# Two-layer graph network: the row loads of the first stage move from SyncE's queue to GpSimd's

**Trace summary.** How to read it: one execution, slowest core, us unless ns; L and a number is a source line. 1 busy time by engine, 2 the same in 40 slices (tenths; PEclk the granted TensorE clock), 3 DMA queues, 4 the chain that set the end, 5 groups by cost and what they waited for, 6 DMA issues and landing times.

```text
span 4152.6 us, 87575 instructions
## 1 busy us (share of the span) xinstructions
PE 3955.1 (95%) x21614; PEld 2937.1 (71%) x21614; DVE 2774.5 (67%) x9237; ACT 1690.6 (41%) x4698; POOL 3045.2 (73%) x3154
## 2 busy tenths in 40 slices
PE   6899999999999999999979999999999999999997
PEld 4677777777777777777757777777677777676675
DVE  3566666677776767676746666666676666676675
ACT  4244444444444444444433333333333333333333
POOL 3777777777777777777747777777777777777774
PEclk9899999999999999999979998999998998999988
DMA  8533333333333333333323333333333333333332
GB/s 269 157 88 93 88 93 89 91 89 91 90 92 92 88 93 88 93 90 91 90 64 87 91 92 90 93 89 93 93 89 93 90 92 89 93 92 90 92 90 67
DMA packets 388406, 396.95 MB, mean 96 GB/s; under 512 B 187200, under 2 KB 320960, under 8 KB 388352
## 3 DMA queue, kind: packets, MB, share of 16 engines
q0 software_dynamic: 150528, 257.10, 25.5%
q1 hardware_dynamic: 220976, 112.64, 10.8%
q10 hardware_dynamic: 16848, 26.60, 1.7%
HBM read 331.60 MB, written 64.43 MB: 95 GB/s over the span
## 4 chain that ended last, share of the span: by engine, by line
PE 57%; POOL 25%; issue 11%; DMA 3%; DVE 2%; ACT 1%; POOLq 0%; ACTq 0%; DVEq 0%; SPq 0%
PE bank L798 57%; POOL gath L495 25%; DMA gath<-f,ints 2%; DMA xT<-in_xT 0%; DVE dots L1013 0%; ACT two L773 0%; DVE prod L1027 0%; DVE prod L1021 0%; DMA f<-two 0%; PE bank L820 0%; DVE prod L1024 0%; PE bank L821 0%; DMA ysb<-in_y 0%; DVE stats L1062 0%; ACT xn L597 0%
## 5 line engine op out<-in xcount | busy, mean ns | idle before, releaser
L495 POOL DMA_INDIRECT gath<-f,ints x3136 | 3009.2, 960 | 1002.8 <-issue 964.3
L798 PEld LDWEIGHTS bank<-sel,prod 128*128 128x128 f32 x12544 | 1697.6, 198 | 649.1 <-DVE prod L1027 207.9
L798 PE MATMUL bank<-sel,prod 128*128 128x64 f32 x12544 | 1653.7, 277 | 133.5 <-DVE prod L1027 113.3
L798 PE MATMUL bank<-weights,h 128*128 128x384 f32 x3136 | 1398.6, 529 | 0.0
L1021 DVE TENSOR_TENSOR prod<-bank,gath 128x256 f32<-128x256 f32 x1568 | 663.1, 423 | 725.6 <-PE bank L798 700.1
L798 PEld LDWEIGHTS bank<-weights,h 128*128 128x128 f32 x3136 | 515.9, 197 | 361.8 <-issue 240.9
L674 ACT ACTIVATE zsum<-bank 128x161 f32<-128x161 f32 x392 | 120.0, 306 | 1123.0 <-PE bank L798 1083.1
L1024 DVE TENSOR_TENSOR prod<-bank,gath 128x192 f32<-128x192 f32 x1568 | 544.3, 347 | 0.0
L579 ACT ACTIVATE h<-bank 128x512 f32<-128x512 f32 x588 | 351.2, 597 | 429.3 <-PE bank L798 421.0
L798 PE MATMUL bank<-ea,weights 32*128 32x512 f32 x784 | 452.3, 657 | 8.3 <-DMA ea<-in_ea 4.6
L572 ACT ACTIVATE zA<-bank 64x128 f32<-64x128 f32 x1568 | 427.6, 273 | 23.2
(11 more groups left out here) (82 smaller groups left out, 2817.3 us busy)
## 6 DMA issues: line engine op xcount, KB each, us to landing
gath<-f,ints POOLq DMA_INDIRECT x3136
acc<-zsum SPq DMA_DIRECT2D x392, 80.5 KB
rows_in<-acc SPq DMA_DIRECT2D x98, 161.0 KB, 3.1
ea<-in_ea SPq DMA_DIRECT2D x196, 64.0 KB
xn<-in_x SPq DMA_DIRECT2D x14, 560.0 KB, 4.8
f<-two ACTq DMA_DIRECT2D x14, 560.0 KB, 5.5
base<-base SPq DMA_DIRECT2D x14, 560.0 KB
xT<-base SPq DMA_DIRECT2D x49, 160.0 KB, 3.2
```

Of the source, the lines that this page charges most:

```text
L495: nc.gpsimd.indirect_dma_start(g_out, None, f_dram[l][:, :], bass.IndirectOffsetOnAxis(ap=idx, axis=0)).then_inc(done, 16)
L798: return nc.tensor.matmul(out, lhsT, rhs, start=start, stop=stop)
```

**Starting point.**

| what | value |
|---|---|
| median of 3 runs | 4145.15 us |
| the profiled execution's own time, its span | 4154.4 us, 4152.6 us |
| mean granted TensorE clock | 0.953 of full speed |
| PE busy in the span | 3955.1 us (95%) |
| POOL busy in the span | 3045.2 us (73%) |
| start of the first gather | 103.37 us |
| DMA share, 20 to 40 us | 0.99 |
| DMA share, 40 to 60 us | 0.83 |

**Task.**

```python
x = _layernorm(x + _L0_gnn_ref(x, node_vec1, edge_attr_4, edge_attr_8, ...))
x = _layernorm(x + _L1_gnn_ref(x, node_vec1, src, dst, edge_attr_4, edge_attr_16, ...))

# a layer
sc_s, sc_v = _fctp_scalar_attr(xs, xv, Wsc0, Wsc1, a)    # the node's own part
f_s, f_v = _fctp_scalar_attr(xs, xv, Wl1_0, Wl1_1, a)    # what the edges gather
w = mlp(edge_scalar_attr)                                # weights of each edge
gs, gv = f_s[edge_src], f_v[edge_src]
# products of w, gs, gv and edge_attr, summed by edge_dst, then projected and added to sc
```

**Patch.** The row loads of all 14 chunks are issued by GpSimd instead of SyncE: the first two before its first chunk, and then, after each addition has ended, the load of the chunk two further on into the buffer just read. SyncE no longer waits for GpSimd in this stage.

```diff
@@ load0 (SyncE)
                 sp.dma_start(xT1[:, b], dram["xT1"][:, k, :]).then_inc(n0[f"turned_in{b}"], 16)
                 sp.dma_start(xT2[:, b], dram["xT2"][:, bass.ds((i + b) * QUADS, QUADS), :]).then_inc(n0[f"turned_in{b}"], 16)
-                if reused(i):
-
-                    sp.wait_ge(n0["base"], i + (b - 1))
-                    sp.sem_inc(s["tick"], 1)
-                sp.dma_start(xn[:, b], x_in[:, k, :]).then_inc(n0[f"in{b}"], 16)
@@ GpSimd
+            def load_rows(i, b):
+                pool.dma_start(xn[:, b], x_in[:, chunk_cols(i, b), :]).then_inc(n0[f"in{b}"], 16)
+
             def base_rows(i, b):
 
                 pool.wait_ge(n0[f"in{b}"], i * 8 + 16)
                 pool.wait_ge(n0["made"], i * CH + (b + 1) * CH)
                 pool.wait_ge(n0["quads"], i * QUADS + (b + 1) * QUADS)
                 nc.gpsimd.tensor_tensor(base[:, chunk_cols(i, b), :], two[:, b, 1], xn[:, b], ALU.add).then_inc(n0["base"], 1)
+                if not isinstance(i, int) or i < CHUNKS - 2:
+
+                    pool.wait_ge(n0["base"], i + (b + 1))
+                    pool.sem_inc(s["tick"], 1)
+                    load_rows(i + 2, b)
+            for b in range(2):
+                load_rows(0, b)
             chunks(pool, base_rows)
```

**Outcome.** Change in run time: +0.17%.

The changed kernel took 4154.37 us, median of 16 runs (4150.65 to 4158.9), beside 4148.97 us for the kernel before (16 runs, 4142.53 to 4154.26). The ratio, estimated over all these runs, is 1.0017 with a 95% interval from 1.0010 to 1.0024, so it is slower by some 4 to 10 us; the two medians alone are 5.4 us apart. The loss is small, but clear of the spread. A run more than 1.5% above the shortest of its kernel counts as a slow one: all runs of the whole kernels are fast, some of the shortened kernels further down are not.

What follows compares the result with a forecast made beforehand. In most of the first stage TensorE and ScalarE handing banks to each other set the pace, about 5.9 us a chunk. Minus 2 for transfers plus 1.5 for the start gave about 0: 4145 us, range 4139 to 4151.

Steps and rivals of the forecast that it cites:

- SyncE was not held up: First stage: rows of x don't delay SyncE, so removing their load from its queue brings almost no turned load to issue earlier.
- GpSimd had the time: First stage: GpSimd can pay for the issue, priced like a gather at 960 ns, having idled 3.43 us before its addition.
- the term of minus 2 us: Two late turned transfers on the first stage's chain each land about 1 us sooner without the row transfer ahead: minus 2 us.
- The start: First turned transfer, 4.28 us before: 1.1 MB of rows now run beside it in another queue, 1 to 2 us lost.
- The strongest rival: Later chunks: three queues share transfer engines, turned data about 1 us late in each, giving 4157 us; slower had chance 0.10.

**Why the prediction was wrong.**

The prediction was no change: 4145 us, at most 4151. Measured were 4154.37 us beside 4148.97, a ratio of 1.0017 with an interval from 1.0010 to 1.0024. About 4 us of the miss in absolute time are the kernel before, which stood at 4145.15 us in three runs and at 4148.97 in sixteen; the rest is a real loss.

**The main cause.** Issued by GpSimd, the row loads make the turned loads that TensorE waits for land later, at the start and in many of the later chunks. The first stage timed by itself, with both layers left out, rose from 118.6 to 123.26 us, and on another chip from 119.42 to 123.7 (there one of six runs took 119.36). In the traces the two halves of the loss are about equal, 1.6 to 2 us each. With 1.1 MB of rows beside the first turned loads, the first matmul starts at about 8.1 us instead of 6.07. With the later rows on GpSimd, the way from the first addition to the last takes about 85.0 us instead of 82.9, and after the start TensorE waits 7.5 to 9.2 us in all for turned data, instead of 3.4 to 6.2.

**That SyncE was not held up, and GpSimd had the time, was right.** The turned load of the chunk looked at was issued at 62.28 us instead of 62.40. GpSimd paid 0.56 us for an issue, less than the 0.96 us of a gather that was taken as its price, and its next addition began at 57.23 us instead of 57.33.

**The step that failed is the term of minus 2 us.** It said that two late turned transfers would each land about 1 us sooner without the row transfer ahead of them in the same queue. They landed later: `xT1` 4.3 us after issue instead of 3.6, `xT2` 6.0 instead of 4.7. TensorE waited for turned data, the start apart, 7.5 us instead of 5.0. For `xT1` there was nothing to win: with the rows on SyncE it landed after 3.65 us (median) where the rows' issue ended 1.8 to 2.5 us ahead of its own, and after 3.64 where it ended longer ahead. For `xT2` the same two medians are 4.78 and 3.83 us, about the 1 us that was hoped for, but the change did not put the rows further ahead. They go out closer to the turned load now: in the chunk looked at their issue ends 0.64 us later, 1.2 us ahead of the turned load instead of 1.96. The sign of the term was wrong: not minus 2 but about plus 2 us.

The Trainium skill says, under "Issuing engines are not separate DMA queues" in "DMA: Bandwidth & Descriptors", that transfers issued by ScalarE, SyncE or GpSimd run on the same 16 DMA engines and interleave. The traces agree: the busy share of those engines over the first 104 us is 0.80 before and after. A third queue gave the same bytes no more room.

**The start was sized about right.** 1 to 2 us were estimated for the rows beside the first turned transfer; the first matmul came 2.0 us later (1.6 without the traces of long runs). With the first two row loads given back to SyncE the stage by itself took 119.63 us instead of 123.26. With them on GpSimd, but issued only when the first turned data had landed, the first matmul was back at 6 us. On one chip that wait won back only 1.2 of 4.3 us (122.52 us beside 123.7 and 119.42); the later chunks stayed slow, 86.84 us from the first addition to the last.

**The strongest rival named the mechanism and oversized it.** It said that three queues would bring the turned data about 1 us late in each later chunk, 12 us in all. The landings were later by that much (0.7 and 1.3 us), but the stretch from the first addition to the last grew by only about 2 us: in the whole changed kernel the chain of waits passes through four late turned transfers after the start, where it was two before, and not through one in each chunk.

**What stays open.** Whether the later turned loads suffer because the rows have a queue of their own, or because GpSimd issues them later: no run separates the two. The traces lean to the second. Where GpSimd's issue ended 1.8 us or more ahead of the turned load, `xT1` landed after 3.6 to 3.7 us (medians), as with SyncE; where it ended closer, after 4.5 us. The chunks were not chosen at random, though: a chunk in which TensorE had stalled has more time ahead of it and may have fewer other transfers beside it. Nor do the halves add up exactly in the times of the first stage by itself. The stage with only the first two rows on GpSimd took 122.86 us, and that with only the later ones there 119.63 us, losses of 4.3 and 1.0 us where the traces give 1.6 to 2 each; four runs each, which spread over 2 to 3 us, don't settle it (the shortest of the 122.86 us ones took 120.58). The whole kernel whose first two row loads wait for the first turned data came out at 1.0001 times the kernel before, but with an interval from 0.9992 to 1.0010, which holds a remaining loss of 2 us as well.

**What to carry to other kernels.**

Moving a load to another engine's queue does more than free the first queue's issue: it also changes when the load goes out, and what it runs beside. Where one load is urgent and another is needed only later, keep the urgent one first, or issue the other once the urgent one has landed, and look at the landing times of the urgent one before and after. When a change acts in 100 us of a 4,150 us kernel, time that stage by itself: that showed within four runs a loss that the pair of whole traces half hid.

**What the runs showed of the hardware that was not expected.**

From the first matmul of the first stage to GpSimd's first addition either 7.8 us pass (three traces) or 9.4 to 10.0 us (eight traces). The recorded granted clock is 1.00 over the first 20 us either way, yet the difference lies in TensorE's own pace. In all traces the first six matmuls take 2.90 us. The next 18, waits included, take 4.52 us in the short form and 6.12 to 6.79 in the long one. Between 10 and 14 us a matmul of 256 columns took 654 ns on average in the whole kernel before (long form) and 448 in the changed one (short form). Why the pace changes sooner or later is not shown. The same kernel shows both forms: the first stage by itself took 7.84 us for this in one trace of the kernel before and 9.44 in another, and in two of the changed kernel 9.44 and 7.83. So two profiled runs of this stage can differ by 2 us with no cause in the kernel. Eleven traces are too few to say whether a later start makes the short form likelier.
